# Spreading the inverse softmax sums of two columns in one transfer out and two in

**Profile.** One profiled execution on the slowest core, in us unless ns is written; L12 is line 12 of the kernel. 1 busy time (PEld: TensorE's weight loads), 2 busy tenths in 40 slices (PEclk: granted clock), 3 DMA queues, 4 the chain that ended last, 5 costly groups with the idle time before them and its releaser, 6 DMA issues.

```text
span 1106.3 us, 18696 instructions
## 1 busy us (share of the span) xinstructions
PE 1063.7 (96%) x7544; PEld 563.5 (51%) x7544; DVE 879.3 (79%) x1313; ACT 388.4 (35%) x668; POOL 464.4 (42%) x377
## 2 busy tenths in 40 slices
PE   8988999999999999999999999999999999999876
PEld 6554554455555555554455555555445554554443
DVE  6978877777878887887777877788667968867587
ACT  4555323233333333322233333343223332333324
POOL 4664544434333444344433334444343353343415
PEclk9989999999999999999999999999999999999998
DMA  9101201111111111101111111112110000000004
GB/s 374 48 16 58 58 30 44 44 44 44 42 37 44 58 44 45 43 21 44 44 44 44 44 35 44 37 42 67 62 44 20 11 11 20 20 2 20 20 0 152
DMA packets 45861, 53.14 MB, mean 48 GB/s; under 512 B 3792, under 2 KB 37200, under 8 KB 45136
## 3 DMA queue, kind: packets, MB, share of 16 engines
q1 hardware_dynamic: 44336, 49.65, 13.6%
q10 hardware_dynamic: 1440, 2.30, 0.6%
HBM read 47.48 MB, written 4.46 MB: 47 GB/s over the span
## 4 chain that ended last, share of the span: by engine, by line
PE 77%; DVE 14%; DMA 2%; issue 2%; ACT 2%; POOL 2%; ACTq 0%; SPq 0%; DVEq 0%
PE proj_ps L376 38%; PE out_ps L376 25%; PE pv_ps L447 4%; PE score_ps L425 4%; DVE rot_s L1284 3%; PE score_ps L433 2%; DVE rot_c L1281 1%; DVE rot_c L1289 1%; DMA rden<-rden_d 1%; DVE attn L1250 1%; PE pv_ps L588 1%; DVE rden_c L1323 1%; DMA m_u<-mask_t_dram 1%; DVE xT L1276 1%; DMA rden_d<-rden_c 1%
## 5 line engine op out<-in xcount | busy, mean ns | idle before, releaser
L376 PE MATMUL out_ps<-w,attn 128*128 128x512 f16 x1536 | 353.5, 380 | 0.8 <-DVE w L1250 0.8
L376 PE MATMUL proj_ps<-xT,w 128*128 128x512 f16 x1524 | 350.6, 380 | 2.0 <-DVE rden L1284 1.1
L376 PEld LDWEIGHTS out_ps<-w,attn 128*128 128x128 f16 x1536 | 150.1, 98 | 184.3 <-issue 6.2
L376 PEld LDWEIGHTS proj_ps<-xT,w 128*128 128x128 f16 x1524 | 141.7, 98 | 177.9 <-issue 18.8
L1127 POOL TENSOR_TENSOR qT<-rot_c,qT 128x512 f16<-128x512 f32 x128 | 148.9, 1164 | 149.6 <-ACT qT L827 149.6
L1281 DVE TENSOR_TENSOR rot_c<-proj_ps,cos_q 128x512 f32<-128x512 f32 x128 | 87.7, 685 | 129.7 <-PE proj_ps L376 129.6
L1173 POOL TENSOR_TENSOR e<-e,mask 128x512 f32<-128x512 f32 x64 | 81.3, 1295 | 233.2 <-ACT e L953 233.2
L1284 DVE TENSOR_TENSOR rot_s<-proj_ps,sin_q 64x512 f32<-64x512 f32 x256 | 176.2, 688 | 3.4
L843 ACT CAST prob<-e 128x512 f16<-128x512 f32 x64 | 39.5, 618 | 346.9 <-POOL e L1178 346.9
L1178 POOL TENSOR_TENSOR e<-e,rden 128x512 f32<-128x512 f32 x64 | 81.7, 1276 | 186.5 <-DMA rden<-rden_d 186.5
L1289 DVE TENSOR_TENSOR rot_c<-rot_c,rot_s 128x512 f32<-128x512 f32 x155 | 134.5, 867 | 5.4
(11 more groups left out here) (214 smaller groups left out, 917.1 us busy)
## 6 DMA issues: line engine op xcount, KB each, us to landing
w_raw<-weights_dram SPq DMA_DIRECT2D x28, 640.0 KB, 3.9
rden<-rden_d SPq DMA_DIRECT2D x128, 128.0 KB, 2.9
x_res<-x_dram SPq DMA_DIRECT2D x3, 1024.0 KB, 17.4
out_dram<-x_res SPq DMA_DIRECT2D x12, 256.0 KB, 2.0
w<-weights_dram SPq DMA_DIRECT2D x2, 640.0 KB, 11.9
cT<-ctx_t_dram SPq DMA_DIRECT2D x4, 256.0 KB, 4.8
x_res<-x_dram ACTq DMA_DIRECT2D x4, 256.0 KB, 5.2
cT<-ctx_t_dram SPq DMA_DIRECT2D x1, 1024.0 KB, 12.7
```

What stands on the lines that cost most here:

```text
L376: last = nc.tensor.matmul(out_ap, a, b, start=i == 0, stop=i == len(terms) - 1)
```

**Starting point.**

- median of 3 runs: 1105.41 us (1103.52 to 1111.13)
- profiled execution, own time: 1108.1 us
- its span: 1106.3 us
- PE busy / DVE / ACT / POOL: 1063.7 us (96%) / 879.3 (79%) / 388.4 (35%) / 464.4 (42%)
- main DMA queue q1: 44,336 packets, 49.65 MB, 13.6% of 16 engines' span
- transfers `rden<-rden_d`: 128 of 128 KB, 2.9 us from issue to landing
- transfers `rden_d<-rden_c`: 64 of 4 KB
- POOL L1127 / L1178 / L1182, mean: 1164 / 1276 / 1356 ns
- POOL L1182 in the body of 500 us, first one: 1.16 us
- ACT L843 / L827 / L849, mean: 618 / 616 / 592 ns
- DVE L1281 / L1284 / L1289, mean: 685 / 688 / 867 ns
- DVE L1250 for `attn`, two of a column: 1.28 us
- twelve L588 matmuls, 128x512, at 1042.74 us: 2.78 us

**Reference program.**

```python
def xattn(x, ctx, mask, Wq, Wk, Wv, Wo):        # x, ctx: 32 x 64 x 512
    q, k = rope(layernorm(x) @ Wq), rope(ctx @ Wk)
    v = ctx @ Wv
    logits = 30 * tanh(einsum(q, k) * 0.0884 / 30)
    p = softmax(where(mask, logits, -1e30))     # e * (1 / sum of e over the keys)
    return einsum(p, v) @ Wo
x = x + xattn(...)
x = x + ffn(layernorm(x))                       # routed values with a gate
```

**Patch.** Both columns of a body go out in one transfer, after both reciprocals, and come back in two transfers (one for each half of the partitions) that each carry both columns. There is one semaphore for each direction in place of one for each column. The waits of `probabilities` and `inverse_sum` follow.

```diff
-        rden_out = [sem(f"rden_out{f}") for f in range(2)]
-        rden_in = [sem(f"rden_in{f}") for f in range(2)]
+        rden_out, rden_in = sem("rden_out"), sem("rden_in")
...
-            def spread(n, f):
-                sp.wait_ge(rden_ok, 2 * n + f + 1)
-                wait(sp, probs, 2 * (n - 1) + f + 1)
-                sp.dma_start(rden_d[f].rearrange("q j c -> (q j) c"),
-                             rden_c[0:P:QUAD // 2, f, :]).then_inc(rden_out[f], 16)
-                sp.wait_ge(rden_out[f], 16 * (n + 1))
+            def spread(n):
+                sp.wait_ge(rden_ok, 2 * n + 2)
+                wait(sp, probs, 2 * n)
+                sp.dma_start(rden_d.rearrange("f q j c -> (q j) f c"),
+                             rden_c[0:P:QUAD // 2, :, :]).then_inc(rden_out, 16)
+                sp.wait_ge(rden_out, 16 * (n + 1))
                 for j in range(2):
-                    sp.dma_start(rden[j * T:(j + 1) * T, f, :].rearrange("p (q c) -> p q c", c=SEG),
-                                 rden_d[f, :, j, :].unsqueeze(0).to_broadcast([T, SEGS, SEG])).then_inc(rden_in[f], 16)
+                    sp.dma_start(rden[j * T:(j + 1) * T, :, :].rearrange("p f (q c) -> p f q c", c=SEG),
+                                 rden_d[:, :, j, :].unsqueeze(0).to_broadcast([T, 2, SEGS, SEG])).then_inc(rden_in, 16)
             for n in range(BODIES):
-                spread(n, 0)
-                spread(n, 1)
+                spread(n)
...
             def probabilities(n, f):
-                pool.wait_ge(rden_in[f], 32 * (n + 1))
+                pool.wait_ge(rden_in, 32 * (n + 1))
...
             def inverse_sum(n, f):
                 dve.wait_ge(den_ps, 2 * n + f + 1)
-                wait(dve, rden_out[f], 16 * n)
+                wait(dve, rden_out, 16 * n)
```

**Forecast.** TensorE, never idle in a steady body, was taken as the bound. 5.5 us of wait and 1.5 of clock, 7 us for each of 25 steady bodies (175), plus about 20 for the rest, gave 1,300 us, range 1,235 to 1,365.

**Outcome.** Slower: a run takes 20.8% more time than it did.

The changed kernel takes 1338.24 us (median of 4 runs, 1334.21 to 1340.43) where the kernel before takes 1107.51 (median of 4): a ratio of 1.2077, 95% interval 1.2037 to 1.2117. The profiled execution took 1340.43 us, its span 1338.6, which is 232.3 us more than the 1106.3 of before. In the changed kernel `values` is L445, `probabilities` L1176, `p_high` L841, `q_low` L1125, `q_high` L825, the query and key rotation begins at L1279 and ends with L1287, L830 and L1311 are the cast and the low half of the keys, and L847 and L1248 are the two halves of the values result.

What follows compares the result with a forecast made beforehand.

Steps and rivals of the forecast that it cites:

- the saved transfers: Sync queue, each body: one transfer out and two in removed, where nothing was said to be short.
- the first column's direct path: Steady body, multiply to first values matmuls: would bear the delay, as these matmuls came 7 us after their operands were ready.
- the order of the queues: ScalarE and GpSimd keep their order, so the second values matmuls start at 531.2 in place of 525.67, 5.5 us later.
- 13.9: Steady body: us from the first multiply on GpSimd to the earliest start of the second column's values matmuls.
- When the multiply starts: First column's multiply on GpSimd, steady body: taken to start at 517.3 us, where before it started at 510.14.
- the larger transfers: Transfers back, each body: 32 more packets per DMA engine at 54 ns each, so up to 1.7 us.
- the clock term: TensorE after its idle time in a steady body: half clock, twelve matmuls 4.32 us against 2.78, 1.5 us more.
- the term for the wait: Steady body: TensorE idles 5.5 us before the second column's values matmuls.
- the term for the rest: First, routing and last bodies: about 20 us together.
- the 25 bodies that were counted as steady: Steady bodies of the kernel: 7 us more for each of 25, 175 us together.
- The lower figure of 1,235 us: Whole kernel: its time if the packets overlap fully and the clock holds; low end of the range.

**Why the prediction was right, and which terms were too small.**

The main cause: one transfer for both columns makes the first column's inverse sums wait for the second column's reciprocal, and on ScalarE and GpSimd, which run their lists in order, other work that was long ready stands behind the late column. In a steady body TensorE then waits 5.3 us for the second column's values matmuls, and after the wait it runs at half clock, which costs another 2.2. With that wait alone put into the kernel before, its transfers as small as they were, it took 1302.0 us in place of 1107.4. With the joint transfers kept and the ready work put ahead of the late column, it took 1131.7 us in place of 1338.2.

**Nothing is won by the saved transfers.** It was said that the sync queue is not where time is short. The packets fell by 1,280 of 44,336, the bytes not at all, and issuing on the sync queue had 0% of the chain that ended last in the kernel before.

**The path of the delay.** It was said that the first column's direct path (multiply, cast, low half, values matmuls) would bear the delay, and that the order of the queues would not. The first part holds: the first column's values matmuls start 11.61 us after the second reciprocal in both kernels. For the second part: a ready query head is cast on ScalarE only behind the late probabilities; GpSimd takes that head's low half before the second multiply; the next head is cast only behind the second column's probabilities, and its low half releases the key rotation. Then come the cast of the keys and, behind it on ScalarE and VectorE, the halves of the first values result, for which the second column's values matmuls wait. The chain that ended last in the changed kernel goes through these steps; only in place of ScalarE's half it has VectorE's low half of the keys (0.69 us), which runs beside it. From the first multiply to these matmuls they take 14.05 us; 13.9 had been added up from the rows of before. The Trainium skill, PSUM — Partial Sum Buffer, section "Engine vs sequencer instructions", puts it in one sentence: "ScalarE/VectorE/GpSimdE queues are strict FIFO." The trace agrees: the second query head's rotation ended at 615.92 us, and its cast began at 625.55, right after the probabilities' cast (625.03) that stood ahead of it.

**When the multiply starts.** It was put at 6.8 us after the second reciprocal, with the larger transfers charged 1.3 us; it came after 6.36. With small transfers and the same wait it came after 5.21 us and the kernel took 1302.0 us. So the larger ones cost about 1.1 us a body, and the 36 us between 1302.0 and 1338.2 are put down to them. In the sum, TensorE's wait had been put at 5.5 us a body; it was 5.3.

**The clock.** 1.5 us a body had been taken from a single run of twelve matmuls after an idle stretch. It was 2.1 to 2.2: in the body looked at, the 4.15 us after the gap ran at a granted clock of 0.50, and TensorE's busy time grew by 46.1 us in 21 bodies. Filling the gaps of 22 bodies with matmuls held the clock at 1.00 there and gave 46.2 us back. The Trainium skill, TensorE: Matmul & The Clock Gate, section "Part 1: The HAM clock gate", has the gate pass either all or half of the pulses. This trace shows just these two levels around the gap: 1.00 (2.4 GHz) in the 26.77 us from the start of the body, 0.50 (1.2 GHz) in the 4.15 us after the gap.

**The sum.** 1,300 us was forecast and 1338.2 measured, inside the range. Two terms were too small. A steady body grew by 7.5 us (37.6 less 30.1), not by 7.0: the clock term was too small, and the term for the wait, a little too large, made up for part of that. The larger miss is the term for the rest, "about 20 for the first, routing and last ones", which was given without a working. At 7.5 us the 25 bodies that were counted as steady make about 187 of the 232.3 us between the spans, so some 45 are left for the rest. By stretches: 157.3 us in the 21 bodies from 3 to 24, 51.0 in the seven from 24 to 31 (7.3 each, as much as a steady one), 15.8 before body 3 and 8.2 after the last masking.

The seven grow as much, but by other waits. Only two times, 6.6 us in all, TensorE waits there for the values result; 29.9 us are waits for three kinds of ScalarE copies of the routing, which stand behind casts of the probabilities in that engine's list and had cost 2.2 us before. With the ready query heads moved ahead of the late column, these three waits fell to 7.7 us and the seven bodies grew by 6 us only. In the last body no query heads stand in the queues: the first column's own path is too long there, its values matmuls wait 4.95 us for GpSimd, and 8 us at the end stayed when the heads were moved ahead in the bodies before it.

The lower figure of 1,235 us, for transfers that overlap fully and a clock that holds, does not add up from its own terms: 4.2 us for 25 bodies and 20 on top of 1105.4 make 1,230. The forecast does not hang on it.

**What to carry to other kernels.**

Before two transfers are joined, ask when each one's first reader could start: the joint one leaves with the later input, and on an in-order engine everything listed behind that reader leaves late with it. A slack measured on the direct path (7 us here, as the first column's low half ended at 514.92 us before the change and its values matmuls began at 522.12) says nothing of the work that shares its queues; follow the list of each engine to the next thing that TensorE waits for. If a late operand can't be avoided, move ready work ahead of it: that order alone took the changed kernel from 1338.2 to 1131.7 us.

**What was not expected of the hardware.**

With the wait put alone into the kernel before, a gap of 4.05 us lowered the clock as one of 5.18 did in the changed kernel: after either, twelve values matmuls took 1.46 us in place of 0.83. It did not always stay low as long: in the body whose gap ends at 254.20 us, the mean of the next 4.15 us was 0.64 and not 0.50, and 6 of the 22 bodies from 2 to 23 lie between 0.63 and 0.66. With 4.68 us of matmuls in the gap of the changed kernel and only 0.76 us of idle left, they took 0.83.

Twice the bytes in one transfer did not take longer to issue: two issues took 1.26 us on the sync queue with 256 KB each and 1.25 with 128 KB. The difference was all in the landing, 3.8 us in place of 2.9 from issue.
